# Mamba scan loop: part of the softplus and the product of dt and u on GpSimd instead of VectorE

**Profiler page.** One profiled execution on the slowest core, in us unless ns is written; L12 is line 12 of the kernel. 1 busy time (PEld: TensorE's weight loads), 2 busy tenths in 40 slices (PEclk: granted clock), 3 DMA queues, 4 the chain that ended last, 5 costly groups with the idle time before them and its releaser, 6 DMA issues.

```text
span 1239.7 us, 14731 instructions
## 1 busy us (share of the span) xinstructions
PE 1046.1 (84%) x4522; PEld 687.2 (55%) x4522; DVE 781.3 (63%) x1813; ACT 629.4 (51%) x1599; POOL 473.6 (38%) x697
## 2 busy tenths in 40 slices
PE   7798788776878999767998999989998999897880
PEld 2446566665444448443565656665656556674770
DVE  4688989894786124696666647665666577424335
ACT  6677778880644320334666366654655466410330
POOL 3957565790144300124214252415242522035450
PEclk9858887898888999877998999999999999989895
DMA  3142321231970000000000000000000000004963
GB/s 108 43 138 70 112 68 60 84 113 58 338 223 1 0 1 6 27 0 1 1 1 1 1 1 1 1 1 0 1 1 1 1 1 1 1 0 141 307 216 102
DMA packets 36764, 69.10 MB, mean 56 GB/s; under 512 B 3848, under 2 KB 21260, under 8 KB 35920
## 3 DMA queue, kind: packets, MB, share of 16 engines
q1 hardware_dynamic: 34432, 63.96, 16.5%
q0 software_dynamic: 2256, 4.21, 0.9%
HBM read 58.69 MB, written 17.72 MB: 62 GB/s over the span
## 4 chain that ended last, share of the span: by engine, by line
PE 33%; DVE 20%; ACT 10%; POOL 8%; issue 6%; DMA 4%; SPq 0%; POOLq 0%; DVEq 0%; ACTq 0%
PE psum L765 4%; PE psum L875 4%; PE psum L974 4%; PE psum L951 4%; DMA rows_to<-arena 3%; PE psum L909 3%; DVE arena L1845 3%; PE psum L899 2%; ACT arena L1411 2%; ACT arena L1268 2%; PE psum L773 2%; PE psum L964 2%; DVE arena L1856 2%; POOL arena L2124 2%; DVE arena L1685 2%
## 5 line engine op out<-in xcount | busy, mean ns | idle before, releaser
L2124 POOL TENSOR_TENSOR arena<-arena 128x1024 f32<-128x1024 f32 x64 | 151.8, 2389 | 70.7 <-DVE arena L1646 40.7
L2166 POOL TENSOR_TENSOR arena<-arena 128x512 f32<-128x512 f32 x48 | 52.7, 1099 | 266.4 <-DVE arena L1824 266.0
L1845 DVE TENSOR_REDUCE arena<-psum 128x1 f32<-128x512 f32 x128 | 87.8, 686 | 98.6 <-PE psum L951 55.4
L974 PE MATMUL psum<-arena 128*128 128x256 f32 x512 | 124.3, 385 | 5.6 <-ACT arena L1426 5.6
L951 PE MATMUL psum<-arena 128*128 128x512 f32 x256 | 125.4, 616 | 2.7 <-ACT arena L1385 2.7
L974 PEld LDWEIGHTS psum<-arena 128*128 128x128 f32 x512 | 98.1, 193 | 46.5 <-issue 27.3
L1426 ACT ACTIVATE arena<-psum 128x512 f32<-128x512 f32 x128 | 73.4, 596 | 60.9 <-PE psum L964 60.2
L1646 DVE TENSOR_TENSOR_SCAN arena<-arena,psum 128x1024 f32<-128x1024 f32 x39 | 88.0, 2275 | 25.8 <-PE psum L618 17.9
L1411 ACT ACTIVATE arena<-psum,arena 128x512 f32<-128x512 f32 x128 | 98.5, 781 | 5.6 <-DVE arena L1847 5.6
L964 PE MATMUL psum<-arena 128*128 128x128 f32 x512 | 77.0, 282 | 26.3 <-DVE arena L1856 23.3
L875 PE MATMUL psum<-arena 128*128 128x512 f32 x192 | 93.8, 615 | 1.8 <-DVE arena L1877 1.8
(11 more groups left out here) (280 smaller groups left out, 2216.0 us busy)
## 6 DMA issues: line engine op xcount, KB each, us to landing
arena<-bc_rows SPq DMA_DIRECT2D x64, 256.0 KB, 3.2
arena<-experts_of SPq DMA_DIRECT2D x31, 384.0 KB, 4.3
experts_of<-in_moe SPq DMA_DIRECT2D x3, 2048.0 KB, 24.7
arena<-in_attn SPq DMA_DIRECT2D x1, 5408.0 KB, 25.2
rows_of<-arena SPq DMA_DIRECT2D x1, 3983.5 KB, 42.5
arena<-in_ffn SPq DMA_DIRECT2D x1, 3136.0 KB, 10.7
arena<-in_in SPq DMA_DIRECT2D x4, 512.0 KB, 5.2
arena<-in_ctx SPq DMA_DIRECT2D x1, 2048.0 KB, 9.7
```

The costliest lines, as they stand in the source:

```text
L974: mm = pe.matmul(psum[:, 6, 0:L], V5[:, kt, (h // 4) * HD:(h // 4 + 1) * HD], PT5[:, kt, :], start=(kt == 0), stop=(kt == KT - 1))
L1845: step(dve.tensor_reduce(nmax[:, g % 4:g % 4 + 1], bank(2 * (h % 2) + m), AX.X, ALU.max, negate=True))
L2124: pool.tensor_tensor(HC[:, it % 3, :].rearrange("p (m t) -> p m t", m=2), H[:, it % 3, :].rearrange("p (m t) -> p m t", m=2), CB[:, it % 4 ...
```

**Old kernel.**

| what | value |
|---|---|
| time, median of three | 1235.96 us |
| the profiled execution's own time | 1241.51 us |
| its span | 1239.7 us |
| mean granted TensorE clock | 0.907 |
| TensorE matmul busy | 1046.1 us, 84% |
| VectorE busy | 781.3 us, 63% |
| ScalarE busy | 629.4 us, 51% |
| GpSimd busy | 473.6 us, 38% |

**Reference program.**

```python
u = silu(conv)                                    # conv of four taps
dt = jax.nn.softplus(dt_r @ W_dt.T + b_dt)        # (b, l, 512)
dA = jnp.exp(dt[..., None] * A)                   # 16 states
dBu = dt[..., None] * Bm[:, :, None, :] * u[..., None]
def step(h, inp):
    dA_t, dBu_t, C_t = inp
    h = dA_t * h + dBu_t
    y = jnp.einsum('bds,bs->bd', h, C_t)
    return (h, y)
```

**Change tried.** The first quarter's softplus stays as it is. For the other three, the first two operations and the product with u move to GpSimd, and so does the small memset; the maximum-and-add and the last sum stay on VectorE. GpSimd does the low part before its product of step 7 (8 in the second quarter), and the product with u before that of step 9 (10). New semaphores carry the order.

```diff
@@ ScalarE
                     if k > 0:
                         act.wait_ge(S["spe_used"], k)
+                    if k > 1:
+                        act.wait_ge(S["low_ready"], k - 1)
@@ VectorE
+                def softplus_sum(k):
+                    dt, dtu, spz = quarter(DT, k), quarter(DTU, k), SPZ[k]
+
+                    dve.wait_ge(S["spl_ready"], k + 1)
+                    dve.scalar_tensor_tensor(out=spz, in0=spz, scalar=0.0, in1=dtu,
+                                             op0=ALU.max, op1=ALU.add).then_inc(S["spe_used"], 1)
+                    dve.wait_ge(S["low_ready"], k)
+                    dve.wait_ge(S["spe_used"], k + 1)
+                    dve.tensor_tensor(dt, spz, dt, ALU.add).then_inc(S["dt_made"], 1)
...
                     if k < 3 and st == 8 + (k == 1):
-                        softplus_out(k + 1)
+                        softplus_sum(k + 1)
@@ GpSimd
+                spe = SPE.rearrange("p (m t) -> p m t", m=2)
+
+                def softplus_low(k):
+                    dt = quarter(DT, k)
+                    pool.wait_ge(S["act_step"], 2 * k + 3)
+                    step(pool.tensor_scalar(dt, spe, 1.0, 1.0, ALU.add, ALU.subtract))
+                    pool.tensor_tensor(dt, spe, dt, ALU.subtract).then_inc(S["low_ready"], 1)
+
+                def dt_times_u(k):
+                    dt = quarter(DT, k)
+                    pool.wait_ge(S["dt_made"], k)
+                    step(pool.tensor_tensor(quarter(DTU, k), dt, quarter(U, k), ALU.mult))
+                    pool.memset(dt.rearrange("p m (b t) -> p m b t", b=2)[:, :, :, 0:1], STEP0_DT).then_inc(S["dt_ready"], 1)
+
                 for it in range(STEPS):
+                    k, st = it // NS, it % NS
+                    if k < 3 and st == 7 + (k == 1):
+                        softplus_low(k + 1)
+                    if k < 3 and st == 9 + (k == 1):
+                        dt_times_u(k + 1)
                     pool.wait_ge(S["h_ready"], it + 1)
```

More of the change, by code:

```diff
@@ L168 @@
     ge_ready ct_copied moved filled mask_ready rank_ps slots_ready picks_ready gsel_ready rows_made sent
-    xst_ps xst_ready gu_ps ge6_ready y6_ready o6_ps o6_ready ys_ready dense_ps dense_added const_ready dve_step ln_var ln_rstd pos_ready o4_scaled t1_ready krs_ready qrs_ready pool_step
+    xst_ps xst_ready gu_ps ge6_ready y6_ready o6_ps o6_ready ys_ready dense_ps dense_added const_ready dve_step low_ready dt_made ln_var ln_rstd pos_ready o4_scaled t1_ready krs_ready qrs_ready pool_step
 """
```

**After the run.** The edit hardly moved the run time (-0.49%).

The changed kernel takes 1229.76 us, the median of 20 runs (1222.81 to 1232.75), against 1234.51 us for the kernel before, also of 20. The ratio is 0.9951 with a 95% interval of 0.9937 to 0.9965. On 1234.5 us that is 6.0 us less, between 4.3 and 7.8.

The account below looks back on a forecast made before the run. VectorE, nearly full in the scan loop, was taken to bound the pace; 15.5 us removed less about 8 given back gains 7.5 us, so 1236 - 7.5 = 1228.5 us, range 1221 to 1236.

Parts of the forecast that it names:

- VectorE's blocks bound the loop: Scan loop: VectorE, nearly full, bounds the pace; softplus blocks between scans leave ScalarE and GpSimd idle, up to 7.4 us.
- 15.5 us come off VectorE, and 8 of them are lost to late work on GpSimd: Later quarters' softplus: 15.5 us of VectorE operations removed from the path, about 8 given back, 7.5 us gained.
- The second quarter suffers from the late low part: Second softplus block: VectorE waits about 2.5 us for GpSimd's add, subtract and subtraction; dt_ready comes some 2.5 us later.
- The prices on GpSimd: Moved operations on GpSimd, per quarter: 3.1 + 2.35 + 2.35, about 7.8 us, as large as its idle hole.
- The other side: Scan loop: GpSimd's 24 us of new work delays state products, sums and scans; 1243 us; slower by over 0.5%: chance 0.07.

**Why the time was forecast nearly right, and part of the reasons wrong.**

- **The time.** 1228.5 us was forecast, with 1221 to 1236 as the range; 1229.76 us was measured, ratio 0.9951 (0.9937 to 0.9965), about 6.0 us faster where 7.5 were forecast. The gain of 0.49% lies just inside the bound of 0.5%, while the forecast gave the larger chance to more than 0.5%.

- **VectorE's blocks bound the loop: right down to a floor.** A block is the softplus work that VectorE does between two scans, and the loop is the time from the first scan to the last gate. The kernel before spent 25.6 us in the three blocks of the later quarters, and 24.5 us in a second trace of it; its loop took 236.4 us, and 230.3 us in the second trace, at a higher clock. With the whole change the blocks took 18.5 us and the loop 226.8 us. With the low part (the add and subtract, and the subtraction) and the product left out altogether the blocks took 15.3 us and the loop 223.6 us. Three other variants with blocks of 12.5 to 20.0 us had loops of 221.9 to 223.4 us, so there the length of the blocks no longer shows; what sets the pace then no run shows.

- **15.5 us come off VectorE, and 8 of them are lost to late work on GpSimd: the step that failed.** The sum came out by luck. The blocks shrank by 7.0 us, so 8.5 us were indeed lost, but only 2.8 us of that is VectorE's wait for late work. The rest, give or take the gaps between operations, is in the two that stayed: the last sum took 9.7 us for three instead of 3.7, and the maximum-and-add 6.0 instead of 5.8. An operation of VectorE with two SBUF inputs and a product or subtraction on GpSimd don't run at the same time. With GpSimd's two full products beside the block cut to 8 columns per half, the same sum took 1.24 us instead of 3.19 and the blocks 12.5 us. This was so before the change too, and the 15.5 us held such waiting: the subtraction took 3.27 and 3.26 us in two blocks and 1.23 us in the one where it met nothing, the add and subtract 1.31 and 1.96 us and 0.69. At the lengths where they met nothing, the three operations come to 3.15 us a block, 9.4 us for three. Less the wait of 2.8 us that is 6.6 us, near the 7.0 measured. What the blocks lose by meeting GpSimd, about 8 us, was the same before and after; it only moved to other operations. By block, gains of 3, 1.5 and 3 us were forecast, and the blocks shrank by 2.1, 1.2 and 3.7 us.

- **The main cause of the measured gain of 6.0 us is the shorter blocks on VectorE, 18.5 us instead of 25.6.** The two halves of the change don't share in it alike. With the low part alone on GpSimd the kernel took 1237.52 us, ratio 1.0025 (1.0000 to 1.0050), and its blocks 29.7 us, longer than before: GpSimd, made late by 6 us of low part, had products to do during the whole block, and the sum and the product waited out one each (3.25 and 3.26 us). With the product alone on GpSimd the blocks took 20.0 us and the loop 222.5 us, and the kernel 1230.69 us, ratio 0.9978 (0.9957 to 0.9999), which is 2.7 us less. So the low part gains nothing while the product stays on VectorE. What it adds once the product has moved isn't settled, as that ratio and the whole change's overlap in their intervals and the loop of that one trace was the shorter one.

- **The second quarter suffers from the late low part: right.** A wait of about 2.5 us was forecast, and 2.77 us was measured. The signal that dt and its product are there (dt_ready) was forecast some 2.5 us later; it came at the same 155.1 us as in the first trace of the kernel before, whose block started 3.7 us later, and 3.2 us later than in the second trace, whose block started at the same time. TensorE's wait for it went from 4.0 us (3.5 in the second trace) to 7.8 us. With the low part a step earlier in that quarter alone, the kernel took 1225.57 us, ratio 0.9912 (0.9887 to 0.9937), 4.8 us less than with the whole change by the ratios: that order cost nearly as much as the whole change gained.

- **The prices on GpSimd.** 3.1 us were estimated for the add and subtract (a tensor_scalar) and 3.64 us measured; 2.35 us for each of the other two, and 2.36 us measured. The sum of 7.8 us per quarter was 8.4 us.

- **The other side did not occur.** GpSimd's new work was feared to hold back the sums and scans by 3 us a quarter more than VectorE gains, which was put at 1243 us (three times 3 us is 9, and gives 1245). The whole change shows no such loss, but half of it does: with the low part alone the loop was 6.7 us longer than that of the kernel before at the same mean clock of 0.928 (237.1 against 230.3 us).

**What to carry to other kernels.**

Before moving an elementwise operation from VectorE to GpSimd, look at what the operations that stay will meet. Those with two SBUF inputs wait out a GpSimd tensor_tensor that is under way, here 3.2 us in place of 1.2, and the work moved can come back in them whole. Price the operation that moves at the length it has where it meets nothing: here 9.4 us and not 15.5, as the rest was waiting that the next operation takes over. Moving the last operation of the block paid here by itself and moving the first two did not. Put the moved work where GpSimd stands idle: one step earlier was worth 4.8 us here by the timed runs. Making the block shorter pays only down to a floor, here a loop of about 223 us. And take more than one trace before reading a few microseconds out of a stage.

**What the runs showed of the hardware that was not expected.**

- VectorE's operations with an input in PSUM were not held up: in the changed kernel, behind the block in the first quarter, the scans stayed at 2.28 to 2.29 us and the input terms at 1.20 to 1.22 us while GpSimd worked without a pause from 79.0 to 103.6 us.
- VectorE's tensor_scalar, with one SBUF input, waited too: in the kernel before it took 0.69 us where it met nothing and 1.96 us where it started at 204.34 us, within a pair of products of GpSimd that ran from 203.38 us.
- GpSimd's tensor_scalar with constants did not hold VectorE's maximum-and-add. In the changed kernel this started at 143.08 us inside a tensor_scalar of 140.94 to 144.57 us and took 1.20 us, and the same 1.20 us in two variants (low part alone, short products). The rule of the Trainium skill's page "SBUF — State Buffer", section "Who interferes with whom", speaks of any GpSimd instruction that reads SBUF; for this one the measurement differs, as far as the end of a GpSimd instruction in the trace can be relied on.
- The loop of the unchanged kernel took 236.4 us in one execution and 230.3 us in another, with mean granted clocks of 0.79 and 0.85 of full speed between 44 and 268 us. A single trace of each kernel would have given the change 9.6 us or 3.5 us of loop.
